# Four of eight even heads weighted by the scale of ScalarE's exponentials, and routing counts in bf16

**Profiler page.** The page is one execution under the profiler, slowest core; times in us unless marked ns, Lnnn a source line. Parts: engine busy times, 40 slices in busy tenths (PEclk is TensorE's granted clock), DMA queues, the critical chain, the costliest instruction groups (busy, mean ns, idle before and its releaser), DMA issues. The chain is left out here.

```text
span 2377.7 us, 44258 instructions
## 1 busy us (share of the span) xinstructions
PE 2168.2 (91%) x16874; PEld 1732.3 (73%) x16874; DVE 1329.3 (56%) x2519; ACT 1111.6 (47%) x1915; POOL 923.3 (39%) x946
## 2 busy tenths in 40 slices
PE   6899896889978999999999899999995999999993
PEld 5788775566655667667676688888874888888893
DVE  6899894899984910045546478887783111111113
ACT  3788784676765645443342455555552111111113
POOL 4788774445553940001101244444452222222222
PEclk8999997999999999999999899999997999999997
DMA  5445653111204786631211323333324756666564
GB/s 149 114 119 139 167 143 91 37 37 37 72 19 170 250 259 205 223 107 36 71 36 45 129 89 109 109 115 114 104 86 175 245 178 178 181 188 191 185 208 153
DMA packets 198465, 312.93 MB, mean 132 GB/s; under 512 B 63729, under 2 KB 174961, under 8 KB 184945
## 3 DMA queue, kind: packets, MB, share of 16 engines
q1 hardware_dynamic: 178192, 254.99, 33.8%
q0 software_dynamic: 13440, 17.90, 4.2%
q10 hardware_dynamic: 6624, 37.23, 4.0%
HBM read 188.62 MB, written 121.45 MB: 130 GB/s over the span
## 5 line engine op out<-in xcount | busy, mean ns | idle before, releaser
L2804 ACT ACTIVATE dec_area<-me_ps_h 128x512 f32<-128x512 f32 (+1 forms) x160 | 88.7, 555 | 424.0 <-PE me_ps_h L2782 414.8
L2845 DVE TENSOR_SCALAR me_yo<-me_ps_y,moe_xg 128x256 f32<-128x256 f32 x72 | 34.8, 484 | 428.1 <-PE me_ps_y L2792 399.6
L2713 POOL DMA_INDIRECT xo<-me_yo,me_row x72 | 112.8, 1567 | 410.8 <-DVE me_yo L2845 337.1
L2247 POOL TENSOR_TENSOR l1x_e<-l1x_e,l1x_ri 128x1024 f32<-128x1024 f32 x64 | 121.8, 1903 | 239.3 <-DVE l1x_ri L2507 239.3
L2782 PE MATMUL me_ps_h<-me_xt,me_w 128*128 128x256 f32 (+1 forms) x1056 | 210.0, 357 | 0.0
L2792 PE MATMUL me_ps_y<-me_w,dec_area 128*128 128x256 f32 x944 | 209.2, 379 | 0.7 <-DVE me_yo L2845 0.7
L2792 PEld LDWEIGHTS me_ps_y<-me_w,dec_area 128*128 128x128 f32 x944 | 178.7, 190 | 25.1 <-issue 1.1
L2782 PEld LDWEIGHTS me_ps_h<-me_xt,me_w 128*128 128x128 f32 x1056 | 181.7, 190 | 20.2
L908 POOL TENSOR_TENSOR l0x_e<-l0x_e,l0x_ri 128x1024 f32<-128x1024 f32 x64 | 120.1, 1898 | 151.0 <-DVE l0x_ri L1155 151.0
L2346 PE MATMUL l1x_ps_p<-l1x_xct,dec_area 128*128 128x256 f32 x512 | 125.0, 389 | 0.7 <-ACT l1x_xct L2432 0.7
L2445 ACT ACTIVATE l1x_e<-l1x_sx 128x1024 f32<-128x1024 f32 x64 | 67.4, 1054 | 116.4 <-DVE l1x_sx L2498 116.2
(11 more groups left out here) (426 smaller groups left out, 5381.6 us busy)
## 6 DMA issues: line engine op xcount, KB each, us to landing
me_w<-in_w SPq DMA_DIRECT2D x33, 2048.0 KB, 9.2
xs<-dec_zero SPq DMA_DIRECT2D x31, 1032.0 KB, 6.6
k<-kv_kt ACTq DMA_DIRECT2D x16, 1024.0 KB, 4.8
v<-kv_va ACTq DMA_DIRECT2D x16, 1024.0 KB, 4.6
l1x_kt<-k SPq DMA_DIRECT2D x16, 1024.0 KB, 5.0
l1x_va<-v SPq DMA_DIRECT2D x16, 1024.0 KB
moe_w_first<-in_w SPq DMA_DIRECT2D x7, 2048.0 KB, 9.6
moe_xg<-xs SPq DMA_DIRECT2D x32, 258.0 KB, 2.9
```

What stands on the lines that cost most here:

```text
L2247: pool.tensor_tensor(e[:, n % 2, u, :, :], e[:, n % 2, u, :, :], spread(ri[:, n % 2, u, :], P), ALU.mult).then_inc(e_scaled, 1)
L2713: pool.indirect_dma_start(token_rows, bass.IndirectOffsetOnAxis(row[:, j % 2, q:q + 1], 0), yo[:, j % 2, q, :], None, compute_op=ALU.add). ...
L2804: act.activation(h[:, j % 2, 2 * i:2 * i + 2, 0:P * size(j)], ps_h[i % HB][:, :, 0:P * size(j)], ACT.Gelu).then_inc(gelued, 1)
```

**Starting point.**

| what | value |
|---|---|
| median of 3 runs | 2382.82 us (2377.5 to 2383.73) |
| the profiled execution's own time | 2379.42 us |
| its span | 2377.7 us |
| busy over the span: PE, DVE, ACT, POOL | 91%, 56%, 47%, 39% |
| busy in 200 to 300 us (layer 0's self attention): PE, DVE, ACT, POOL | 90.3, 91.3, 76.7, 77.9 us |
| busy in 1600 to 1700 us (layer 1's cross attention): PE, DVE, ACT | 99.8, 80.2, 56.3 us |
| matmuls of the first product of counts (L2415) | 32, for eight groups |
| TensorE's output product (L738) at 206.71 us | had waited 0.18 us |

**Task.**

```python
# layer 0, self attention: 32 sequences of 128, 16 heads of 16; no projection of queries apart from keys
dot = jnp.einsum('bhid,bhjd->bhij', g, g)
nrm = jnp.linalg.norm(g, axis=-1)
corr = dot / (nrm[..., :, None] * nrm[..., None, :] + 1e-08)
corr = corr * m                          # m: causal (the window of 128 spans the sequence)
corr = (corr + 1.0) / 2.0
gene_means = jnp.mean(corr, axis=3)
denom = gene_means + 0.5
sum_inv = jnp.sum(1.0 / denom, axis=2, keepdims=True)
gene_fitness = 1.0 / (denom * sum_inv)
weighted = corr * gene_fitness[..., None]
masked = weighted * m + (1.0 - m) * NEG
return jax.nn.softmax(masked, axis=-1)   # then times v, output projection, residual, layernorm
...
# layer 1, mixture of experts: 8 experts, top 2
onehot = jax.nn.one_hot(eid, E, dtype=jnp.int32)
pos = jnp.take_along_axis(jnp.cumsum(onehot, axis=0), eid[:, None], axis=1)[:, 0] - 1
keep = pos < C
```

**Patch.**

`weigh_even` multiplies only heads 0 to 3 of the even unit. For heads 4 to 7 ScalarE takes one exponential a head, straight from `c`, with the head's fitness as its scale for each partition. The fitness of the even unit is written to a tile of its own, `fse`, with two slots, in place of a PSUM slice. The one-hot choices and both matrices of ones of the routing counts are bf16 in place of f32.

```diff
--- before.py
+++ after.py
@@ -398,6 +398,7 @@
 
     G = 4
     VR, XR = 4, 5
+    DH = 4
     LAST = norms.NC - 1
     rn, lno, ln = norms.rn, norms.lno, norms.ln
     with ExitStack() as stack:
@@ -411,7 +412,7 @@
         ops = kit.sb("ops", [P, 2, 2, 4, P])
         f = kit.sb("f", [P, 2, HALF, P])
         c = kit.sb("c", [P, 2, 2, HALF, P])
-        fs = kit.sb("fs", [P, 2, HALF])
+        fs, fse = kit.sb("fs", [P, 2, HALF]), kit.sb("fse", [P, 2, HALF])
         wt = kit.sb("wt", [P, 2, HALF, P])
         e = kit.sb("e", [P, 2, 2, HALF, P])
         on3 = kit.sb("on3", [P, 3, HD])
@@ -588,7 +589,7 @@
                 def weigh_even(n):
                     item_done(dve, fit_done, n)
                     slot_free(dve, exped, n, 1, 2)
-                    dve.tensor_tensor(wt[:, 0, :, :], c[:, n % 2, 0, :, :], spread(small(3)[:, 0:HALF], P), ALU.mult).then_inc(weighted0, 1)
+                    dve.tensor_tensor(wt[:, 0, 0:DH, :], c[:, n % 2, 0, 0:DH, :], spread(fse[:, n % 2, 0:DH], P), ALU.mult).then_inc(weighted0, 1)
 
                 def row_sums(n):
                     item_done(dve, causal, 2 * n + 1)
@@ -607,7 +608,8 @@
                     item_done(dve, inv_summed, n)
                     dve.reciprocal(small(2), small(0)).then_inc(suminv_done, 1)
                     item_done(dve, suminv_done, n)
-                    dve.scalar_tensor_tensor(out=small(3)[:, 0:HALF], in0=st[:, n % 2, 1, 0, :], scalar=0.25, in1=small(2)[:, 0:HALF],
+                    slot_free(dve, exped, n, 2, 2)
+                    dve.scalar_tensor_tensor(out=fse[:, n % 2, :], in0=st[:, n % 2, 1, 0, :], scalar=0.25, in1=small(2)[:, 0:HALF],
                                              op0=ALU.mult, op1=ALU.mult)
                     slot_free(dve, weighted1, n, 2)
                     dve.scalar_tensor_tensor(out=fs[:, n % 2, :], in0=st[:, n % 2, 1, 1, :], scalar=0.25, in1=small(2)[:, HALF:2 * HALF],
@@ -773,7 +775,12 @@
                     i = 2 * n + u
                     item_done(act, weighted1 if u else weighted0, n)
                     slot_free(act, e_transposed, i, 4, 2)
-                    act.activation(e[:, n % 2, u, :, :], wt[:, u, :, :], ACT.Exp).then_inc(exped, 1)
+                    if u:
+                        act.activation(e[:, n % 2, 1, :, :], wt[:, 1, :, :], ACT.Exp).then_inc(exped, 1)
+                    else:
+                        for h in range(DH, HALF):
+                            act.activation(e[:, n % 2, 0, h, :], c[:, n % 2, 0, h, :], ACT.Exp, scale=fse[:, n % 2, h:h + 1])
+                        act.activation(e[:, n % 2, 0, 0:DH, :], wt[:, 0, 0:DH, :], ACT.Exp).then_inc(exped, 1)
 
                 def copy_et(n, which):
                     slot_free(act, applied, n, 1)
@@ -2145,7 +2152,7 @@
         ln = kit.sb("ln", [P, 2, 4, G])
         neg, half, eps = (kit.sb(n, [P, G]) for n in ("neg", "half", "eps"))
         rw = kit.sb("rw", [P, 2, EXPERTS])
-        ones, upto = kit.sb("ones", [P, P]), kit.sb("upto", [P, P])
+        ones, upto = kit.sb("ones", [P, P], BF16), kit.sb("upto", [P, P], BF16)
         prio, region = kit.sb("prio", [P, EXPERTS]), kit.sb("region", [P, EXPERTS])
         through = kit.sb("through", [P, EXPERTS, EXPERTS])
         levels = kit.sb("levels", [P, 2, EXPERTS, MAX_GROUPS])
@@ -2153,7 +2160,7 @@
         xr = kit.sb("xr", [P, G, 2, P])
         lg = kit.sb("lg", [P, 2, G, EXPERTS])
         eq, big = kit.sb("eq", [P, G, EXPERTS]), kit.sb("big", [P, G, EXPERTS])
-        hot = kit.sb("hot", [P, TOPK, G, EXPERTS])
+        hot = kit.sb("hot", [P, TOPK, G, EXPERTS], BF16)
         best, pick = kit.sb("best", [P, TOPK, G]), kit.sb("pick", [P, G])
         gk = kit.sb("gk", [P, 5, G])
         base = kit.sb("base", [P, TOPK, TILES + 1, EXPERTS])
```

**Outcome.** The edit hardly moved the run time (-0.19%).

| | before | after |
|---|---|---|
| median of 18 runs | 2377.57 us (2373.05 to 2383.73) | 2373.80 us (2370.93 to 2378.72) |
| span of the profiled execution | 2377.7 us | 2371.9 us |
| period of the self attention (median of 31) | 9.88 us | 9.98 us |
| busy in 200 to 300 us: PE, DVE, ACT, POOL | 90.3, 91.3, 76.7, 77.9 us | 91.9, 94.9, 85.9, 84.8 us |
| from layer 1's first cross attention residual (L2514, later L2521) to the first expert output (L2845, later L2852) | 493.2 us | 489.5 us |

The ratio of the times is 0.9981 with a 95% interval of 0.9973 to 0.9989: 4.5 us less, between 2.6 and 6.4 us. The kernel before stood at 2382.82 us in its first three runs and at 2377.57 us in all 18.

The account below looks back on a forecast made before the run. VectorE was taken to pace the 9.9 us self attention stage through a chain over TensorE and ScalarE, with TensorE full at the routing counts. The sum was 2382.8 + 1.5 - 4.3, or 2380.0 us, between 2371 and 2392.

Parts of the forecast that it names:

- the likeliest case: Whole kernel: time stays within 0.3% of before, given a chance of 0.55; 0.20 for faster, 0.25 for slower.
- The routing term: Routing counts on a full TensorE: bf16 drops 48 of 64 passes, about 0.1 us each, so 4 to 5 us go.
- The saving of VectorE's halved weighting: Even weighting in self attention: 1.22 us becomes about 0.65, and the saving turns into waiting before the odd correlation.
- The step on the duration: VectorE's even weighting, halved by the change, was to fall from 1.22 us to about 0.65.
- That the saving is worth nothing: VectorE's 0.6 us saved becomes a wait of about 0.75 us at the odd correlation; nothing reaches the end.
- ScalarE's share: Even exponentials in self attention: five instead of one take 1.9 to 2.1 us for 1.05, 0.8 to 1.0 us more.
- The slip of the copies: ScalarE's copies of the transposed operands, after the even exponentials, start 0.3 to 0.5 us later.
- What of that reaches the period: Self attention: TensorE's waits of 0.18 and 0.27 us absorb nearly all the slip, leaving 0.05 us an item.
- the term for each item: Self attention: 0.05 us more an item, 1.5 us over 32 items.
- The way to a slower kernel: Self attention: scaled exponentials above 0.4 us each, or delayed copies before the odd scores, add 0.4 us an item: 2391 us.

**Why the prediction was right in its result, and where its steps missed.**

The kernel became 0.19% faster (ratio 0.9981, 0.9973 to 0.9989), which is within the 0.3% forecast as the likeliest case. The forecast ratio was 2380.0 / 2382.8 = 0.9988, and 2373.8 us lies in the range of 2371 to 2392 us. Of the 6.2 us between 2380.0 and 2373.8, 5.2 us are those by which the kernel before itself came out lower in more runs (2377.57 us).

**The cause of the outcome** is the bf16 routing counts. With these alone the kernel took 2371.50 us against 2378.26, a ratio of 0.9975 (0.9961 to 0.9989). With the four heads alone it took 2380.37 us, a ratio of 1.0011 (1.0000 to 1.0022). The two deviations sum to -0.14%; the whole change gave -0.19%, well inside the intervals.

**The routing term** was forecast as 4 to 5 us, for 48 instructions fewer on a full TensorE at 0.1 us each, and entered the sum as 4.3. Its size held by luck; its arithmetic did not. There are sixteen groups, not eight, and two instructions a product, not four, so 64 instructions became 32. The stretch from layer 1's first residual to its first expert output took 493.2, 494.4, 494.2, 493.2 and 493.1 us in five traces with f32 counts, and 489.5 and 488.0 us in two with bf16: 493.6 less 488.75, so 4.9 us. Part of that is where TensorE's granted clock falls to half. In two of the f32 traces (494.4 and 494.2 us) it did so in the output product ahead of the last residual, which took 5.3 to 5.4 us for 3.7. In the other three it was 397.5 us from the first counts to VectorE's step behind the last, and in the two with bf16 393.6 and 393.3 us: 3.9 to 4.2 us less. The 4.2 us are made up of 2.2 us over the thirteen distances between the groups in the full stream (mostly 0.20 us each), 0.3 us from there to the first of the two groups that VectorE waits for, 0.8 us from that to the last, and 0.8 us in the last, where VectorE went on after 0.34 us for 1.17. The 5.9 us of the ratio reach from 2.6 to 9.3 us and hold all of these. So both factors were wrong: about 0.54 us for each of eight groups was forecast, and it was 0.20 us for most of the first fourteen of sixteen and 0.8 us for the last two.

**The saving of VectorE's halved weighting** was forecast as 1.22 us falling to 0.65, and all of the difference turning into a wait ahead of the odd correlation. That nothing of it reaches the end of the kernel holds. The step on the duration failed: the weighting of 128x512 takes 1.23 us, that of 128x1024 took 1.22, and the wait is 0.17 us, not 0.75. The change also moved the factor from PSUM to SBUF, and VectorE's multiplication with both inputs in SBUF and GpSimd's work next to it held each other up. With the factor of the same four heads in PSUM VectorE took 687 ns and GpSimd's odd weighting 1897 ns; in the change they took 1228 and 2331 ns. With all eight heads on VectorE and only the factor moved to SBUF it was 1760 ns for 1221 and 2864 for 1898, and the kernel lost 0.39% (0.22 to 0.55%). In the trace after the change VectorE's weighting starts at 197.13 us, under a GpSimd mask that lasts until 197.82, and GpSimd's weighting at 197.79: VectorE had 0.69 us of that mask ahead of it and took 0.54 us more, GpSimd had 0.57 us of VectorE's instruction ahead of it and took 0.43 us more. With all eight heads on VectorE it was 0.68 us ahead and 0.54 more, and 1.11 us ahead and 0.97 more. All four delays are what was left of the other engine's instruction less 0.14 to 0.15 us, so each waits for most of it, though not for all. The Trainium skill states in "SBUF — State Buffer", section "Who interferes with whom", that a VectorE instruction with two SBUF inputs contends with a GpSimd instruction that reads SBUF, and that one with at most one such input does not, outside the modes that use both ports. The durations of both engines, long with the factor in SBUF and short with it in PSUM, agree with it.

**That the saving is worth nothing** was still right, and the kernel with the factor in PSUM shows it: its weighting is 0.54 us shorter than in the change, and VectorE waits 0.65 us ahead of the odd correlation for 0.17, since TensorE's scores and ScalarE's guard set when that may begin. Its time was 1.0008 of before (0.9994 to 1.0022).

**ScalarE's share** was forecast as 0.8 to 1.0 us more an item. Four scaled exponentials took 1.27 us together, 391 ns each and 0.29 us from one start to the next, and the fifth 0.62 us: 1.89 us for 1.05, so 0.84 us. The Trainium skill, "ScalarE: Activation LUTs", section "What ACT_TABLE_LOAD costs", gives for an activation 186 ns + 0.833 ns an element, about 93 ns for a pointer operand (here the scale for each partition) and about 93 ns of overlap between neighbours. By its figures one takes an estimated 386 ns; the trace has 391.

**The slip of the copies** of the transposed operands was forecast as 0.3 to 0.5 us. It was 0.16 us: the copies start 1.55 us after the odd correlation for 1.39. From the first exponential to the copies it is 1.69 us, as the exponentials overlap, and before it was 1.53 us with the wait of 0.48.

**What of that reaches the period** was forecast as 0.05 us an item, left over after TensorE's waits had taken up the slip. It was 0.10 us (9.98 for 9.88), by another way: ScalarE comes later to the odd exponentials, GpSimd to their mask and then to the bias on x, and VectorE's residual, the step before its next even correlation, waits for that bias. In the change and with the factor in PSUM the residual follows the bias by 0.09 us and takes 0.42 us, where before it followed by 0.19 and took 0.36, and the period is 9.98 us. That GpSimd's weighting is 2331 or 1897 ns makes no difference to it. With only two scaled heads, 0.46 us more of ScalarE instead of 0.84, the period was 9.88 again, and the residual as before. In the whole change three of the first items, before the layer norm's outputs (from 131 us) lengthen ScalarE's round, also came every 9.88 us. So the term for each item was half of what it should have been: some 24 items at 0.10 us are 2.4 us for the forecast 1.5. The heads alone measured 2.6 us (0 to 5.2), which is too wide to test that sum.

**The way to a slower kernel**, 0.4 us more an item by costlier exponentials or by the copies ahead of the odd scores, did not come about: the exponentials took 0.39 us each, and the copies did not hold back the odd scores, ahead of which TensorE still waited 0.32 us for VectorE.

**What to carry to other kernels.**

When work is halved, look at where its operands lie afterwards as well: moving one small factor from PSUM to SBUF gave back the whole saving and slowed the engine beside it. Before work is taken off the busiest engine, look at what its next wait would be; VectorE was busy 94.7 us of the 100 from 100 to 200 us and still had nothing to gain, because a chain through TensorE and ScalarE already made it wait 0.18 us ahead of each odd correlation. For small products on a full TensorE, count the instructions per product in the trace and the groups in the code, and take the price from the distance between neighbours, not from the length of one instruction; then look for the few at the end that another engine waits for, as each of those was worth up to four of the others here.

**What the runs showed of the hardware.**

- VectorE's f32 multiplication of 128x512 took 687 ns with one input in PSUM and 1228 ns with both in SBUF beside a GpSimd that reads SBUF; GpSimd's multiplication of 128x1024 beside it took 1897 and 2331 ns.
- The delays of both engines were what was left of the other's instruction less 0.14 to 0.15 us (0.54 of 0.69, 0.43 of 0.57, 0.54 of 0.68 and 0.97 of 1.11 us).
- An f32 product of the routing counts, with a 128x128 operand, was two loads of 191 ns and two matmuls; in bf16 one load of 98 ns and one matmul.
- Behind a wait of 3.65 us of TensorE the two f32 products kept VectorE for 1.17 us where the granted clock was 0.50 (1.2 GHz), and for 0.73 to 0.74 us where it was 1.00 (2.4 GHz); in bf16 it was 0.34 us at 0.50 and 0.32 us at 1.00.
- Where TensorE's granted clock fell to half (1.2 GHz) inside an f32 output product of 16 matmuls of 128x256, the product took 5.3 to 5.4 us, and 3.7 us where it stayed at 1.00 (2.4 GHz).
